# State sums by transfers that add on arrival, and an expert sum kept in two parts

**Profile.** The page is one execution under the profiler, slowest core; times in us unless marked ns, Lnnn a source line. Parts: engine busy times, 40 slices in busy tenths (PEclk is TensorE's granted clock), DMA queues, the critical chain, the costliest instruction groups (busy, mean ns, idle before and its releaser), DMA issues.

```text
span 1518.5 us, 29770 instructions
## 1 busy us (share of the span) xinstructions
PE 1285.2 (85%) x10740; PEld 1111.1 (73%) x10740; DVE 1274.9 (84%) x2807; ACT 894.8 (59%) x1918; POOL 1294.0 (85%) x638
## 2 busy tenths in 40 slices
PE   2455969899897989899898989989798989989996
PEld 1334858878786878878787877878687887878884
DVE  3868998989898998989898998989899898989540
ACT  2666657575756657575765758565675757564201
POOL 2999989989998999989898999989899998987022
PEclk9556979999999999999999999999999999999997
DMA  4231313234160613415160433416051431512132
GB/s 162 98 141 56 144 40 131 81 123 131 44 210 32 178 45 147 108 64 190 43 210 3 164 90 125 129 43 211 29 166 60 152 102 70 171 43 57 44 79 76
DMA packets 75093, 159.03 MB, mean 105 GB/s; under 512 B 7425, under 2 KB 57794, under 8 KB 66498
## 3 DMA queue, kind: packets, MB, share of 16 engines
q1 hardware_dynamic: 74946, 157.12, 32.2%
HBM read 113.58 MB, written 9.44 MB: 81 GB/s over the span
## 4 chain that ended last, share of the span: by engine, by line
PE 33%; DVE 27%; issue 17%; POOL 14%; ACT 5%; DMA 3%; SPq 0%; DVEq 0%; POOLq 0%; ACTq 0%
PE mb L1111 14%; DVE h L864 11%; POOL yside L479 8%; PE mb L1130 6%; PE hT L1098 5%; POOL v L468 5%; DVE acc L908 4%; ACT ytmp L586 2%; PE mb L1120 2%; PE mb L1139 2%; DVE y L888 2%; DMA late<-rw_rows 2%; PE mb L1213 2%; POOL mixT L491 2%; DVE qkv L908 1%
## 5 line engine op out<-in xcount | busy, mean ns | idle before, releaser
L864 DVE TENSOR_TENSOR_SCAN h<-abar,v 128x512 f32<-128x512 f32 x512 | 619.6, 1211 | 10.2 <-POOL v L468 8.6
L572 ACT ACTIVATE abar<-dt,negA 128x512 f32<-128x512 f32 x480 | 333.2, 694 | 361.9 <-DVE h L864 361.7
L468 POOL TENSOR_TENSOR v<-u,bb 128x1024 f32<-128x1024 f32 x224 | 528.1, 2362 | 5.6 <-DMA u<-u_next 5.5
L1111 PE MATMUL mb<-whi,xhi 128*128 128x192 f16 x2048 | 506.9, 248 | 3.0 <-DVE outt L1024 1.4
L1111 PE MATMUL mb<-wlo,xhi 128*128 128x192 f16 x2048 | 506.6, 247 | 0.0
L1111 PE MATMUL mb<-whi,xlo 128*128 128x192 f16 x2048 | 506.5, 247 | 0.0
L479 POOL TENSOR_TENSOR yside<-yside,ytmp 128x768 f32<-128x768 f32 x224 | 413.4, 1845 | 86.3 <-ACT ytmp L586 85.6
L1098 PE MATMUL hT<-ident,h 128*128 128x128 f32 x2048 | 288.1, 287 | 137.2 <-ACT ytmp L586 72.4
L1098 PEld LDWEIGHTS hT<-ident,h 128*128 128x128 f32 x2048 | 240.9, 148 | 172.4 <-DVE h L864 139.0
L908 DVE SCALAR_TENSOR_TENSOR acc<-mb,rws,acc 128x192 f32<-128x192 f32 x896 | 312.5, 406 | 40.4 <-PE mb L1111 38.2
L1130 PE MATMUL mb<-wo,mixT 128*128 128x256 f32 x1024 | 256.7, 411 | 45.4 <-DVE outt L1024 39.7
(11 more groups left out here) (134 smaller groups left out, 1256.8 us busy)
## 6 DMA issues: line engine op xcount, KB each, us to landing
bb<-b_rows SPq DMA_DIRECT2D x64, 1024.0 KB, 8.5
late<-rw_rows SPq DMA_DIRECT2D x64, 512.0 KB, 7.5
xt<-x_dram SPq DMA_DIRECT2D x16, 512.0 KB, 5.8
dt<-dt_next SPq DMA_DIRECT2D x16, 512.0 KB, 6.9
u<-u_next SPq DMA_DIRECT2D x16, 512.0 KB, 7.5
late<-x2a SPq DMA_DIRECT2D x16, 512.0 KB, 2.9
late<-late SPq DMA_DIRECT2D x16, 512.0 KB, 3.8
out_dram<-outt SPq DMA_DIRECT2D x16, 512.0 KB, 3.0
```

What stands on the lines that cost most here:

```text
L468: g.tensor_tensor(v[:, n % 4], src[:], bb[:, n, :].unsqueeze(1).broadcast_to([P, CH, L]), ALU.mult).then_inc(v_done, 1)
L572: a.activation(abar[half][:], src[:, half, :], ACT.Exp, scale=negA[:, half, n:n + 1]).then_inc(abar_done, 1)
L864: w.tensor_tensor_scan(h[:, n % 2, half, :], abar[half][:], v[:, n % 4, half, :], 0.0, ALU.mult, ALU.add).then_inc(scan_done, 1)
L1111: ins = m.matmul(dst, s[:, xs, c, t * P:(t + 1) * P], wt[:, c, e * QKV:(e + 1) * QKV], start=j == 0, stop=j == len(parts) - 1)
```

**Timings so far.**

- time, median of 3: 1510.6 us (1509.29 to 1517.9)
- the profiled execution's own time: 1520.26 us
- its span: 1518.5 us
- TensorE busy: 1285.2 us (85%)
- GpSimd busy: 1294.0 us (85%)
- VectorE busy: 1274.9 us (84%)
- ScalarE busy: 894.8 us (59%)
- chain that ended last: PE 33%, DVE 27%, issue 17%, POOL 14%, ACT 5%, DMA 3%
- DMA engines' share: 32.2%

**Reference program.**

```python
# per batch: 16 states n, h is (tokens, channels)
h[t] = exp(dt[t] * A[n]) * h[t-1] + dt[t] * B[t, n] * x[t]
y[t] = sum over n of h_n[t] * C[t, n]            # + x * D, + residual

rw   = gating(layernorm(x2))                      # (tokens, 16 experts)
qkv  = sum over e of rw[:, e] * (layernorm(x2) @ Wqkv[e])    # 16 experts, 192 columns
attn = causal_softmax(q k^T / 8) v
out  = x2 + sum over e of (attn * rw[:, e]) @ Wo[e]
```

**Change tried.**

`ytmp` and `yside` get a fourth tile. For states 1 to 8 ScalarE multiplies all four tiles, VectorE does no readout, and the sum into `yside` is a transfer issued by GpSimd that adds on arrival; the next state's transfer waits for it to land (`landed_c`), and ScalarE waits for the landing of two states back. States 0 and 9 to 14 stay with GpSimd and VectorE. At step 13 VectorE adds tile 0 of `yside` to y (`fold`). The experts' sum is kept as two: acc (experts 0 to 7) and qkv (8 to 15), the second started by ScalarE at expert 8, and GpSimd adds acc to qkv at step 4 of the next period. One of GpSimd's `mix_heads` moves from step 15 to step 0 of the next period. The constant `ones` moves into `outt`.

```diff
 LATE_AT = {1: [13], 2: [14], 3: [15]}
 EXPERT_AHEAD = (6, 9, 10, 11, 12)
 LATE = [e for es in LATE_AT.values() for e in es]
-FIRST_EXPERT = 6
+SECOND_SUM = 8
 
 MIX_AT = {1: 2, 2: 3}
 OUT_AT = {0: [0, 1], 4: [2], 5: [3]}
...
 
 
 OFF = list(range(NS - 1))
-READ_ORDER = [(n, k) for n in range(NS) for k in range(2) if k == 0 or n not in OFF]
+BY_DMA = list(range(1, 9))
+BY_POOL = [n for n in OFF if n not in BY_DMA]
+FOLD_AT = 13
+READ_ORDER = [(n, 0) for n in BY_POOL] + [(NS - 1, k) for k in range(2)]
 READS = len(READ_ORDER)
 SCALES = len(OFF)
 
...
 def scaled(b, n):
 
     return b * SCALES - (SCALES if n < 0 else 0) + sum(1 for state in OFF if state <= n % NS)
+
+
+def added(b, n):
+
+    if n % NS in BY_DMA:
+        return 16 * (b * len(BY_DMA) + BY_DMA.index(n) + 1)
+    return b * len(BY_POOL) - (len(BY_POOL) if n < 0 else 0) + BY_POOL.index(n % NS) + 1
 
 
 def step(steps, name, b):
...
         ccur = sb("ccur", [P, T, NS])
         bb = sb("bb", [P, NS, L])
         v = sb("v", [P, 4, CH, L])
-        ytmp = sb("ytmp", [P, 2, T - 1, D])
-        yside = sb("yside", [P, T - 1, D])
+        ytmp = sb("ytmp", [P, 2, T, D])
+        yside = sb("yside", [P, T, D])
         h = sb("h", [P, 2, CH, L])
 
         x2a = sb("x2a", [P, T, D])
...
 
             def add_c(i, n):
 
-                wait(pool, scaled_c, scaled(i, n))
+                pool.wait_ge(scaled_c, scaled(i, n))
                 if n == 0:
 
                     wait(pool, read_out, i * READS)
+                elif n - 1 in BY_DMA:
+                    pool.wait_ge(landed_c, added(i, n - 1))
                 else:
-                    wait(pool, added_c, scaled(i, n) - 1)
-                g.tensor_tensor(yside[:], y_next[:, 1:4, :] if n == 0 else yside[:], ytmp[:, n % 2],
-                                ALU.add).then_inc(added_c, 1)
+                    pool.wait_ge(added_c, added(i, n - 1))
+                if n in BY_DMA:
+                    first = 1 if n == BY_DMA[0] else 0
+                    g.dma_start(yside[:, first:T, :], ytmp[:, n % 2, first:T, :], accum_op=ALU.add).then_inc(landed_c, 16)
+                else:
+                    g.tensor_tensor(yside[:, 1:T, :], (y_next if n == 0 else yside)[:, 1:T, :], ytmp[:, n % 2, 1:T, :],
+                                    ALU.add).then_inc(added_c, 1)
 
             def mix_heads(i, b, t):
 
...
                 for n in range(NS):
                     if "scan" in before and n == 0:
                         add_c(i - 1, NS - 2)
+                    if "output" in on and n == 0:
+                        mix_heads(i - 1, i - 3, 1)
                     if "scan" in on:
                         if n == 0:
                             wait(pool, u_moved, (i + 1) * 16)
+                        if n - 2 in BY_DMA:
+                            add_c(i, n - 2)
                         if n + 2 < NS:
                             b_times_u(i, n + 2, u)
-                        if n - 2 in OFF:
+                        if n - 2 in BY_POOL:
                             add_c(i, n - 2)
+                    if "attend" in on and n == 4:
+
+                        for k in range(2):
+                            wait_read(pool, i, f"e{NE - 1}.{k}")
+                        g.tensor_tensor(qkv[:], qkv[:], acc[:], ALU.add).then_inc(merged, 1)
                     if "output" in on and n in MIX_AT:
                         mix_heads(i, i - 3, MIX_AT[n])
                     if isinstance(i, int) and i == -1 and n == 12:
...
                         if "attend" in before:
                             wait_filled(pool, i - 1, "rw")
                         g.tensor_tensor(rwn[:], rwb[:], over_experts(rinv[:]), ALU.mult).then_inc(rwn_done, 1)
-                    if "attend" in on and n in (14, 15):
-                        if n == 14:
-                            wait_read(pool, i, "pv")
-                        mix_heads(i, i - 2, n - 14)
+                    if "attend" in on and n == 14:
+                        wait_read(pool, i, "pv")
+                        mix_heads(i, i - 2, 0)
 
             iterations(pool, one)
 
...
                 if n == 2:
                     act.wait_ge(c_moved, (i + 1) * 16)
 
-                wait(act, added_c, i * SCALES + max(n - 1, 0))
-                for t in (2, 3, 1):
-                    if t == 1:
+                if n - 2 in BY_DMA:
+                    act.wait_ge(landed_c, added(i, n - 2))
+                elif i > 0 or n > 1:
+                    act.wait_ge(added_c, added(i, n - 2 if n > 1 else (-2, -3)[n]))
+                if n == BY_DMA[0]:
+                    wait(act, y_folded, i)
+                for t in (2, 3, 0, 1) if n in BY_DMA else (2, 3, 1):
+                    if t == 1 and n not in BY_DMA:
 
                         act.wait_ge(read_out, read_by_vector(i, n, 0))
-                    ins = a.activation(ytmp[:, n % 2, t - 1, :], hT[t // 2][:, t % 2 * D:(t % 2 + 1) * D], ACT.Copy,
+                    dst = yside[:, 0, :] if t == 0 and n == BY_DMA[0] else ytmp[:, n % 2, t, :]
+                    ins = a.activation(dst, hT[t // 2][:, t % 2 * D:(t % 2 + 1) * D], ACT.Copy,
                                        scale=(c_next if n < 2 else ccur)[:, t, n:n + 1])
                 ins.then_inc(scaled_c, 1)
 
...
                 a.activation(y0[:, lo:hi], shared("stat")[:, lo:hi], ACT.Ln).then_inc(act_stat, 1)
                 act.wait_ge(act_stat, step(ACT_STAT, "ln", i + 1))
                 a.activation(y0[:, lo:hi], y0[:, lo:hi], ACT.Exp, scale=-0.5).then_inc(act_stat, 1)
+
+            def start_sum(i, e):
+
+                for k in range(2):
+                    what = f"e{e}.{k}"
+                    wait_filled(act, i, what)
+                    for t in (2 * k, 2 * k + 1):
+                        ins = a.activation((acc if e == 0 else qkv)[:, t, :], shared(what)[:, (t % 2) * QKV:(t % 2 + 1) * QKV],
+                                           ACT.Copy, scale=rws[:, t, e:e + 1])
+                    ins.then_inc(freed(what), 1)
 
             def empty(i, what, dst, src):
 
...
                             a.activation(xhi[:, (i - 1) % 2, k, :], shared(f"xh.{k}")[:], ACT.Copy).then_inc(act_proj, 1)
                     if "scan" in on and n + 1 < NS:
                         decay(i, n + 1, 1, dt)
-                    if "project" in on and n == FIRST_EXPERT:
-
+                    if "project" in on and n == 6:
                         wait_read(act, i, "logit")
                         for k in range(2):
-                            what = f"e0.{k}"
                             wait_read(act, i, f"e{NE - 1}.{k}")
-                            wait_filled(act, i, what)
-                            for t in (2 * k, 2 * k + 1):
-                                ins = a.activation(acc[:, t, :], shared(what)[:, (t % 2) * QKV:(t % 2 + 1) * QKV],
-                                                   ACT.Copy, scale=rws[:, t, 0:1])
-                            ins.then_inc(freed(what), 1)
+                        start_sum(i, 0)
                     if isinstance(i, int) and i == 0 and n in (2, 4, 6, 8):
 
                         act.wait_ge(vec_split, step(VEC_SPLIT, "scale", 0))
...
 
                             wait(act, mixed, (i - 2) * T)
                             empty(i, "pv", atT[:], shared("pv")[:])
+                    if "project" in on and n == 13:
+                        start_sum(i, SECOND_SUM)
                     if "attend" in on:
                         b = i - 2
                         if n == 5:
-                            for k in range(2):
-                                wait_read(act, i, f"e{NE - 1}.{k}")
+                            act.wait_ge(merged, i - 1)
                             a.activation(vv[:], qkv[:, :, 2 * HD:3 * HD].unsqueeze(2).broadcast_to([P, T, 2, HD]),
                                          ACT.Copy).then_inc(v_twice, 1)
                             wait_filled(act, i, "q")
...
                     dve.wait_ge(c_moved, (i + 1) * 16)
                 if n > 0 and k == 0:
 
-                    dve.wait_ge(read_out, read_by_vector(i, n - 1, k))
+                    dve.wait_ge(read_out, read_by_vector(i, n, k) - 1)
+                if n == FOLD_AT:
+                    dve.wait_ge(y_folded, i + 1)
                 if n == NS - 1 and (not isinstance(i, int) or i > 0):
 
                     dve.wait_ge(act_proj, step(ACT_PROJ, "xh", i - 1))
                     dve.wait_ge(x2b_moved, i * 16)
                 if n == NS - 1:
 
-                    dve.wait_ge(added_c, (i + 1) * SCALES)
+                    dve.wait_ge(added_c, added(i, NS - 2))
                 for t in (2 * k, 2 * k + 1) if n == NS - 1 else (0,):
-                    start = yside[:, t - 1, :] if t > 0 else y_next[:, 0, :] if n == 0 else y[:]
+                    start = yside[:, t, :] if t > 0 else y_next[:, 0, :] if n == 0 else y[:]
```

(35 more changed lines are left out.)

**Predicted.** No single engine bounded the kernel before; TensorE was to become the bound, leaving at most 8.7 us a batch. A third, 3 us, over 17 periods is about 50 us won, hence 1462 us, range 1415 to 1560.

**Outcome.** New time over old: 1.0324, so slower.

The changed kernel takes 1566.28 us (median of 4, 1562.46 to 1570.95) against 1514.25 us for the kernel before on the same chip: a ratio of 1.0324, 95% interval 1.0291 to 1.0357. It is 3.2% slower, 52 us.

A forecast was written before the change was run, and what follows sets the result against it.

The forecast's parts named there:

- the landing time of the transfers: Adding transfers of states 1 to 8: each estimated to land in 4.5 to 6 us, from plain ones at 2.9 to 3.8.
- it fits, barely: Transfers of states 1 to 8: a landing of 4.5 to 6 us was set against a step of 5.2 us.
- a mean step of 5.2 us: States 1 to 9 of the kernel before: 41.9 us for eight steps, the time each transfer has to land.
- up to 7.5 us, "when they are not" quiet: Plain transfers of the same 512 KB: landing up to 7.5 us when the queues are not quiet.
- The rival that was named: Transfer chain: issue to landing about 6.3 us, 1.1 too long each, 141 us lost less 50 won; slower by over 1%: 0.24.
- a third of TensorE's 8.7 idle us: Each batch: at most 8.7 us to win (85 less 76.3); a third, 3 us, expected, as TensorE still waits in turn.
- 17 periods: Whole run: 3 us won in each of 17 batch periods (16 batches and the pipeline's ends), about 50 us.
- One term of the sum: VectorE per batch: loses eight readouts and one expert, gains one small addition of about 0.4 us: 4.9 us less.
- The experts' sum in two parts: VectorE loses one expert of four 0.406 us instructions; ScalarE gains the scalings; GpSimd gains one sum, acc into qkv.
- 0.4 us was estimated: VectorE's one small addition per batch: about 0.4 us, counted within its 4.9 us less.

**Why the prediction was wrong.**

The prediction was 1462 us (range 1415 to 1560, faster with 0.64); the kernel took 1566.28 us, 3.2% more than before.

**The main cause** is the last of the eight adding transfers, that of state 8. It is issued at steps 10 to 11 of a batch, within a microsecond or two of three transfers of 1 MB that spread the next batch's B over the partitions (the spreads) and of a load of 512 KB. In seven of 16 batches it landed only after 10.4 to 12.2 us, where those of states 1 to 7 take 4.6 us in the median; its first packet started 5.5 to 6.1 us after the issue, and not 1.4 to 1.5 as in quiet queues. GpSimd's next side sum and ScalarE's scaling two states on waited for it, TensorE's next transposition for ScalarE, and step 12 (from the scan of state 12 to that of state 13) took 13 to 15 us instead of 6.1 (5.3 in batch 1). Over the run step 12 is 59.8 us longer, 53.4 of it in these seven batches; the kernel lost 52 us. With state 8 alone put back to GpSimd and VectorE the kernel took 1495.53 us, 1.3% less than before. With state 1 put back instead, as many transfers in series and as many bytes, it took 1551.09 us, 2.3% more.

**The step that failed** is the landing time of the transfers, and with it "it fits, barely". The prediction took one figure for all eight, 4.5 to 6 us, from plain transfers in quiet queues, and set it against a mean step of 5.2 us. For seven of the eight that was right: 106 of 112 landed within 6 us, and the steps in which they run got 21 us shorter together, not longer. For the eighth it was wrong: 4.9 to 12.2 us, 7.6 in the median. The trace of the kernel before had the warning: its own spreads took 8.5 us to land in the median, the first three are issued around the scan of state 11 in every batch, and while they run the DMA engines are busy 76% (columns: window, its length, then busy us and instructions of PE, PEld, DVE, ACT, POOL, then clock, DMA share, GB/s):

```profile
bb<-b_rows SPq DMA_DIRECT2D x64, 1024.0 KB, 8.5
```

```profile
853.50:866.50 13.00, 12.40 (x120) 10.69 (x118) 11.95 (x23) 11.69 (x24) 13.00 (x8) 1.00 0.76 287
```

The prediction named the longer landing, up to 7.5 us, "when they are not" quiet, but never asked at which state that is. A copy chain has to be laid over the calendar of the other transfers, step by step; the mean step says nothing about the one that collides.

**The rival that was named** (all eight a little too slow, 1.1 us each in 16 batches, about 1600 us) came nearer to the time than the forecast, by luck: its reason did not hold. Had it held, the kernels with state 1 and with state 8 put back would have taken the same time, since both have seven transfers in series; they took 1551.09 and 1495.53 us.

**The gain came out near its size for a batch, in part by luck.** The prediction expected 3 us a batch, a third of TensorE's 8.7 idle us, and no row stood for the third. In the kernel with seven transfers the period of a batch (mean of batches 3 to 13) is 83.7 us, against 86.6 before: 2.9 us. In time that is 21 us and not 50: the expectation multiplied it by 17 periods, but eleven periods of 2.9 us make 32 us, and the first two periods, in which the pipeline fills, got 10 us longer together (82.9 and 80.3 us there, 73.9 and 79.2 before). One term of the sum was also off: VectorE was to lose 4.9 us a batch, and in the changed kernel it is busy 36 us less over 16 batches, 2.3 a batch; this decided nothing that the runs show. Busy time in a stretch of 950 us of the kernel before (columns as above):

```profile
300.00:1250.00 950.00, 854.04 (x7354) 743.08 (x7352) 854.01 (x1898) 607.55 (x1309) 880.93 (x429) 0.98 0.35 112
```

The changed kernel in the same stretch:

```profile
300.00:1250.00 950.00, 836.65 (x7216) 728.36 (x7215) 804.41 (x1744) 640.82 (x1420) 810.66 (x432) 0.98 0.59 154
```

And the kernel with state 8 put back:

```profile
300.00:1250.00 950.00, 862.52 (x7585) 752.77 (x7583) 850.33 (x1848) 670.06 (x1486) 861.70 (x454) 1.00 0.59 157
```

TensorE's work is the same in all three, so its instructions in the same stretch measure progress: 7354 before, 7216 after, 7585 with seven. DMA share and GB/s are alike in the last two, so the mean load of the DMA engines is not what slows the changed kernel. Neither is TensorE's granted clock: it is 0.98 in this stretch before and after. With seven transfers it is 1.00, and how much of that kernel's gain is the clock's was not separated.

**The experts' sum in two parts** was counted as work off VectorE. Alone it moved nothing (ratio 0.9999, 0.9979 to 1.002). Without it the changed kernel took 1575.86 us, about 10 us more, but the two 95% intervals overlap slightly, so that this is not sure.

**Moving the burst instead** did not help. With the spreads held back until state 8 had landed, state 8 landed in 4.5 to 6.1 us, but the copy of dt at the end of the batch, now 1.2 to 3.6 us behind the last spread and not 6.4, landed after 13.0 us in the median instead of 6.9. ScalarE waited 105.2 us for it, and the kernel took 1565.28 us. In this order of issue the last third of a batch held the transfers that it had, and not half a megabyte more.

It is open why the spreads are issued just ahead of the transfer in one batch and a microsecond behind it in another, which makes state 8 late in about every second batch. Most of the other batches were not free either: in five of them the copy of dt landed after 11.5 to 13.8 us, and ScalarE waited 45.4 us for dt over the run. What keeps the late transfer from starting is open too. It was not tried to start the series a state earlier.

**What to carry to other kernels.**

When work moves from an engine to transfers, look up for each transfer of the series which others are in flight at its issue, and what waits for its landing; the median of the landings hides the one that counts. A mean DMA share, here 0.35, says little about the stretch that counts: in 13 us around the spreads it was 0.76 before anything was added. If one member of a series collides, taking that one out can be worth more than all the others bring, and delaying the other side did not help here, since what stands behind it had no slack of its own.

**What the hardware showed that was not expected.**

An adding transfer keeps the DMA engines longer for its bytes than the plain ones here: by the queue rows of the changed kernel 65.02 MB of adding transfers took 22.4% of 16 engines' span of 1561.9 us, which is 186 GB/s while at work, and the 157.12 MB of the rest took 32.1%, 313 GB/s. Packets of 4 KB took 0.34 us in the median when adding and 0.16 us when plain. In quiet queues 384 KB (state 1) landed in 3.9 us and 512 KB in 4.5 to 4.6. The Trainium skill, "DMA: Bandwidth & Descriptors", section "Anatomy of one DMA", has a fit, for transfers that GpSimd issues, of about 2.0 us plus the bytes at 436 GB/s. An estimate from it for 512 KB is 3.2 us; the adding transfers of this trace took 1.3 us more, and here the measurement decides.

The Trainium skill, "DMA: Bandwidth & Descriptors", section "SWDGE vs HWDGE vs iDMA", says that each DMA engine takes turns between the queues that GpSimd's and the other engines' transfers feed. The transfer of state 8 lands late beside 3.5 MB of others, although it is on a queue of its own, which agrees with shared engines. But taking turns does not by itself explain a first packet that starts 4.0 to 4.6 us later than in quiet queues, while the largest packets of the others (8 KB) took 0.4 to 0.6 us on average. When the spreads were issued 1.68 us or more after it (the second of them), the transfer started on time and its packets took 0.45 to 0.47 us instead of 0.34, so there it shared. What decides between the two was not measured.

VectorE's one added instruction, the sum of tile 0 of `yside` into y (128x256), took 0.4 to 2.5 us, 1.28 in the median, where 0.4 us was estimated. Its row, with durations in ns (min/median/max):

```profile
L936 DVE TENSOR_TENSOR y<-y,yside x16: 398/1283/2466, 109.1 to 1429.4; 128x256 f32<-128x256 f32 x16
```

The trace shows when it stretches. In 14 of the 16 batches a side sum of GpSimd (`yside`) was running when it started, and it ended 0.28 to 0.29 us after that sum had ended. In the first batch, where it took 2.47 us, the end of a product and a whole side sum of GpSimd fell into its time. In the last no work of GpSimd ran beside it, and it took 0.40 us. So it goes by what GpSimd is doing; a run that moves one of the two was not made. It cost no time that the steps show (step 13 got 15.8 us shorter over the run).
